# A recommender kernel whose chunks are contracted by a table of turns

**Profile.** How to read it: one execution, slowest core, us unless ns; L and a number is a source line. 1 busy time by engine, 2 the same in 40 slices (tenths; PEclk the granted TensorE clock), 3 DMA queues, 4 the chain that set the end, 5 groups by cost and what they waited for, 6 DMA issues and landing times.

```text
span 207.4 us, 7723 instructions
## 1 busy us (share of the span) xinstructions
PE 185.1 (89%) x3306; PEld 158.0 (76%) x3306; DVE 133.4 (64%) x445; ACT 116.4 (56%) x320; POOL 127.3 (61%) x150
## 2 busy tenths in 40 slices
PE   3799999944999999997999996959999679999995
PEld 2455554634889999997999885959998569989984
DVE  6710999999999999847565665748384779002300
ACT  2246878781909787736565654648463655024522
POOL 3777777887777777777777777777777750000000
PEclk9999999997599999998799999988999978999979
DMA  5998000000000001010001000000010000000000
GB/s 142 289 221 222 16 10 15 13 6 17 16 14 16 16 16 19 16 19 13 17 13 22 14 16 16 16 13 16 19 18 16 13 16 5 0 3 3 3 3 0
DMA packets 12486, 6.93 MB, mean 33 GB/s; under 512 B 3346, under 2 KB 12178, under 8 KB 12452
## 3 DMA queue, kind: packets, MB, share of 16 engines
q1 hardware_dynamic: 8356, 4.33, 9.1%
q0 software_dynamic: 4096, 2.11, 6.0%
HBM read 6.43 MB, written 0.00 MB: 31 GB/s over the span
## 4 chain that ended last, share of the span: by engine, by line
POOL 56%; issue 18%; PE 17%; DVE 4%; DMA 2%; ACT 1%; POOLq 1%
POOL rows L283 56%; PE psum L622 17%; DMA rows<-in_rows,idx 2%; DVE left_space L441 1%; DVE pairs L421 1%; POOLq L57 1%; DVE pairs L426 1%; DVE blocks L293 0%; ACT left_space L534 0%; DVE left_space L437 0%; DVE dense_t L294 0%; DVE start_row L291 0%; DVE stems L409 0%; ACT left_space L524 0%; ACT left_space L614 0%
## 5 line engine op out<-in xcount | busy, mean ns | idle before, releaser
L283 POOL DMA_INDIRECT rows<-in_rows,idx x128 | 126.1, 985 | 41.4 <-issue 38.7
L622 PE MATMUL psum<-blocks,pairs 64*64 64x64 f32 (+1 forms) x1536 | 39.4, 232 | 6.5 <-DVE w_space L437 4.0
L622 PEld LDWEIGHTS psum<-blocks,pairs 64*64 64x64 f32 (+1 forms) x1536 | 35.4, 145 | 12.4 <-issue 12.1
L409 DVE STREAM_TRANSPOSE stems<-rows 128x256 f32<-128x256 f32 x16 | 7.2, 448 | 39.5 <-DMA rows<-in_rows,idx 39.4
L622 PE MATMUL psum<-left_space,top 128*128 128x128 f32 (+1 forms) x144 | 22.6, 319 | 3.8 <-ACT left_space L528 3.3
L497 ACT COPY blocks<-stems 32x256 f32<-32x256 f32 x64 | 25.5, 399 | 0.6
L622 PE MATMUL psum<-w_rest,w_sb 128*128 128x400 f32 x64 | 23.5, 532 | 1.1 <-DVE w_rest L310 1.1
L421 DVE TENSOR_TENSOR pairs<-psum,stems 128x224 f32<-128x224 f32 (+6 forms) x112 | 23.9, 285 | 0.5
L622 PEld LDWEIGHTS psum<-left_space,top 128*128 128x128 f32 (+1 forms) x144 | 19.6, 217 | 5.8 <-ACT left_space L528 3.7
L488 ACT ACTIVATE stems<-stems 128x128 f32<-128x128 f32 x16 | 5.0, 310 | 33.4 <-DVE stems L409 28.3
L622 PEld LDWEIGHTS psum<-w_rest,w_sb 128*128 128x128 f32 x64 | 12.9, 203 | 11.6 <-issue 2.5
(11 more groups left out here) (81 smaller groups left out, 233.6 us busy)
## 6 DMA issues: line engine op xcount, KB each, us to landing
w_sb<-in_L_rec_W SPq DMA_DIRECT2D x4, 512.0 KB, 7.0
rows<-in_rows,idx POOLq DMA_INDIRECT x128, 2.3
top<-in_W_top SPq DMA_DIRECT2D x2, 512.0 KB
w_space<-in_L_rec_W SPq DMA_DIRECT2D x2, 256.0 KB, 3.2
w_sb<-in_L_rec_W SPq DMA_DIRECT2D x4, 128.0 KB, 6.2
ids_sb<-in_ids SPq DMA_DIRECT2D x1, 64.0 KB, 1.8
dense<-in_dense_ctx SPq DMA_DIRECT2D x1, 32.0 KB, 3.2
top_ctx<-in_W_top SPq DMA_DIRECT2D x1, 32.0 KB
```

Source lines behind the costliest of these rows:

```text
L283: pool.indirect_dma_start(rows[:, c % CT, j * D:(j + 1) * D], None, table, bass.IndirectOffsetOnAxis(idx[:, g:g + 1], 0)).then_inc(gathere ...
L409: nc.vector.transpose(stems[:, c % SLOTS, :, 0:F], rows[:, c % CT, :]).then_inc(stems_ready, 1)
L622: return nc.tensor.matmul(*args, **kw)
```

**Timings so far.**

| | before |
|---|---|
| median of 3 runs | 209.48 us (207.95 to 210.74) |
| profiled execution, its time | 209.19 us |
| profiled execution, its span | 207.4 us |
| TensorE busy | 185.1 us (89%) |
| DVE busy | 133.4 us (64%) |
| ACT busy | 116.4 us (56%) |
| GpSimd busy | 127.3 us (61%) |
| chain that ended last, shares | POOL 56%, issue 18%, PE 17%, DVE 4% |

**Computes.**

```python
e = stack([tbl_f[ids[:, f]] for f in range(32)], axis=1)      # 512 x 32 x 32
x, res = e, []
for W in (W0, W1):                                            # 1024 x 128, 4096 x 128
    z = einsum('bhd,bmd->bhmd', e, x).reshape(512, -1, 32)
    x = einsum('bpd,pj->bjd', z, W)
    res.append(x)
z = sum(concatenate(res, axis=1), axis=-1)                    # 512 x 256
h = concatenate([z, dense_ctx], axis=1)                       # 512 x 272
h = maximum(h @ W_top1 + b_top1, 0)
h = maximum(h @ W_top2 + b_top2, 0)
y = h @ W_top3                                                # 512 x 1
```

**Modification.** The pairing of chunks ends with tile 2: tile 3's four chunks are contracted one by one. A table says for every turn c what TensorE folds, which contractions (number, half) it makes and which tower step (tile, step) it runs ahead of forming chunk c. From turn 9 on the contractions stand closer to the chunk that was formed last; in turns 13 to 15 it is the chunk just before. From turn 7 on (`LATE`), DVE and ACT copy chunk c-1's sums ahead of turning and spreading chunk c, where before they copied behind it.

```diff
-NP = NC // 2
+NP = (T - 1) * CT // 2
+NA = NP + CT
...
+        TURNS = {
+            3: (None, [(0, 0)], None),
+            4: (None, [(0, 1)], None),
+            5: (0, [(1, 0)], None),
+            6: (None, [(1, 1)], None),
+            7: (1, [(2, 0)], (0, 0)),
+            8: (None, [(2, 1)], (0, 1)),
+            9: (2, [(3, 0), (3, 1)], (0, 2)),
+            10: (3, [(4, 0)], (1, 0)),
+            11: (None, [(4, 1)], (1, 1)),
+            12: (4, [(5, 0), (5, 1)], (1, 2)),
+            13: (5, [(6, 0), (6, 1)], (2, 0)),
+            14: (6, [(7, 0), (7, 1)], (2, 1)),
+            15: (7, [(8, 0), (8, 1)], (2, 2)),
+        }
+        LATE = 7
...
 # DVE
-            for c in range(3, NC - 1):
+            for c in range(3, NC):
+                if c >= LATE:
+                    save_far(c - 1)
                 turn_rows(c)
                 form_products(c)
-                save_far(c - 1)
-            save_far(NC - 2)
-            turn_rows(NC - 1)
-            form_products(NC - 1)
+                if c < LATE:
+                    save_far(c - 1)
             save_far(NC - 1)
...
 # ACT
-            for c in range(CT - 1, NC - 1):
-                n, half = divmod(c - CT + 1, 2)
-                t, step = divmod(c - 2 * CT + 1, CT)
+            for c in range(CT - 1, NC):
+                _, sums, tower = TURNS[c]
+                if c >= LATE:
+                    save_near(c - 1)
+                    if tower[1] == 0:
+                        save_x(tower[0])
                 for _ in form_blocks(c):
                     pass
-                save_near(c - 1)
-                if t >= 0 and step == 0:
-                    save_x(t)
-                if half:
-                    save_parts(n)
-                if t >= 0 and step < 3:
-                    tower_step(step, t)
-            save_near(NC - 2)
-            save_x(T - 2)
-            save_parts(NP - 2)
-            for step in range(2):
-                tower_step(step, T - 2)
-            for _ in form_blocks(NC - 1):
-                pass
-            save_parts(NP - 1)
+                if c < LATE:
+                    save_near(c - 1)
+                if tower and tower[1]:
+                    tower_step(tower[1], tower[0])
+                for n, step in sums:
+                    if step:
+                        save_parts(n)
+                if tower and not tower[1]:
+                    tower_step(0, tower[0])
             save_near(NC - 1)
-            tower_step(2, T - 2)
-            save_parts(NP)
+            save_parts(NA - 1)
             save_x(T - 1)
...
 # TensorE
-            for c in range(CT - 1, NC - 1):
-                n, half = divmod(c - CT + 1, 2)
-                t, step = divmod(c - 2 * CT + 1, CT)
-                if half == 0 and n:
-                    add_parts(n - 1)
-                sum_chunks(n, (half,))
-                if t >= 0 and step < 3:
-                    tower_step(step, t)
+            for c in range(CT - 1, NC):
+                add, sums, tower = TURNS[c]
+                if add is not None:
+                    add_parts(add)
+                if tower and tower[1]:
+                    tower_step(tower[1], tower[0])
+                for n, step in sums:
+                    sum_chunks(n, (step,))
+                if tower and not tower[1]:
+                    tower_step(0, tower[0])
                 form_chunk(c)
-            add_parts(NP - 3)
-            sum_chunks(NP - 2)
-            tower_step(0, T - 2)
-            add_parts(NP - 2)
-            tower_step(1, T - 2)
-            sum_chunks(NP - 1)
-            form_chunk(NC - 1)
-            add_parts(NP - 1)
-            tower_step(2, T - 2)
-            sum_chunks(NP)
-            add_parts(NP)
+            add_parts(NA - 2)
+            sum_chunks(NA - 1)
+            add_parts(NA - 1)
```

More of the change, by code:

```diff
@@ L526, in save_x @@
             def save_x(t):
-                act.wait_ge(x_summed, (t + 1) * 2 if t < T - 1 else NP + 1)
+                act.wait_ge(x_summed, (t + 1) * 2 if t < T - 1 else NA)
                 nc.scalar.copy(inter, ps_x).then_inc(x_saved, 1)
@@ L671, in sum_chunks @@
             def sum_chunks(n, steps=(0, 1)):
-                if n < NP - 1:
+                if n < NP:
                     c, width, own = 2 * n + 1, X2, slice(0, X2)
                 else:
-                    c, width = NC - 2 + n - (NP - 1), X
+                    c, width = n + NP, X
                     own = slice(c % 2 * X, (c % 2 + 1) * X)
@@ L703, in add_parts @@
                 pe.wait_ge(parts_saved, n + 1)
-                if n < NP - 1:
+                if n < NP:
                     t, own, adds = n // 2, slice(n % 2 * X2, (n % 2 + 1) * X2), fold2
                 else:
-                    c = NC - 2 + n - (NP - 1)
+                    c = n + NP
                     t, own, adds = T - 1, slice(c % CT * X, (c % CT + 1) * X), fold
```

**Forecast.** TensorE was taken to bound the end by work put off. Idle time and slow matmuls saved, less folds and short waits, were walked through the turns: chunk 15 near 180 us, 9 us off the span, 200.4 us, range 197 to 205.

**Outcome.** The edit saved 7.2% of the run time.

The changed kernel takes 193.52 us (median of 10 runs, 193.12 to 196.69), the kernel before 209.2 us beside it (median of 10). The ratio is 0.928, 95% interval 0.924 to 0.933: 7% faster.

The account below looks back on a forecast made before the run.

Parts of the forecast that it names:

- TensorE bounds the end, by work that it put off.: End of the kernel: TensorE is some 13 us behind, forming chunk 15 at 189.32 us though its rows are turned at 172.68.
- 8.0 us of idle time should go.: TensorE from 90 us on: waits of 3.3 us on the interaction's copy and 2.5, 1.2, 1.0 us on DVE's evictions go.
- Matmuls after idling ran slowly, an estimated 3 us more.: TensorE right after its waits: sixteen matmuls took 3.68 us against 2.05 later; an estimated 3 us more to gain.
- walking through the turns with these durations, chunk 15 starts near 180 us: Turns up to chunk 15: stepping through them with the profiled durations puts chunk 15's start near 180 us, from 189.32 us.
- Behind chunk 15 the last contraction and tower are unchanged.: End of the kernel, after chunk 15 starts: last contraction and tower stay as they were, leaving 9 us off the span.
- Two more folds and short waits: Cost on TensorE: two more folds of about 0.6 us, and short waits as contractions follow their chunk's copies at once.
- the strongest case against: Last seven turns: products wait for the previous chunk's evictions; 1.3 us new wait in each returns the gain, 209.5 us.

**Why the prediction was right in kind and wrong in size.**

Forecast were 200.4 us with a range of 197 to 205; measured were 193.52 us. The direction was right, the gain too small by 6.9 us.

**The main cause of the result.** TensorE does the same work after chunk 3's first matmul, some 128 us at full clock, and does it in 130.7 us where it took 146.7. It stands still 9.1 us less and is busy 6.9 us less, with slow matmuls gone; 1.6 us of the latter, in the last tower, are not clearly the change's. It takes both halves of the change: with TensorE's table of turns alone the kernel took 199.28 us (3.4% less than the kernel before beside it), with the early copies alone 205.05 us (1.0% less); the whole change took 193.5 us (6 to 7% less). That nothing but TensorE's work is left to set the pace is shown by 12.0 us of extra matmuls, which made the changed kernel 11.85 us longer and the kernel before only some 4 us.

**"TensorE bounds the end, by work that it put off."** Held. Chunk 15 is formed 3.6 us after its rows are turned, where it was 16.6 us.

**"8.0 us of idle time should go."** Held, a little small: TensorE's waits fell from 10.0 to 1.1 us. One reason given was wrong: the tower's first step already came behind the contractions at the two turns in question. The 3.3 us on the copy of the interaction went because ACT now makes it ahead of spreading the next chunk. With the early copies alone, both of those waits were gone under TensorE's old order.

**"Matmuls after idling ran slowly, an estimated 3 us more."** Right in kind, and less than half in size. Four slow stretches cost 6.7 us in that trace. The first three, 5.0 us, stand behind waits of 1.1 to 2.5 us, and matmuls put into those waits brought the full clock back: groups of 3.68, 2.81 and 1.99 us then took 2.05, 2.05 and 1.16. The Trainium skill (TensorE: Matmul & The Clock Gate, "A second HAM failure mode: psum-queue depth-cycling") says of another kernel that frequent short pauses between groups of matmuls make the clock fall and rise, and that throughput is lost in between. This trace agrees: a wait of 1.14 us stood ahead of 3.60 us at 0.53 of the clock. With those waits filled, a later wait for DVE's copies grew from 1.22 to 2.32 us, so in the old order not all that a full clock gives back reaches the end.

**The step that failed: the sizes behind "walking through the turns with these durations, chunk 15 starts near 180 us".** That was to be some 9.3 us sooner than before. Chunk 15 started at 176.60 us, 12.7 us sooner, although chunk 3 had started 1.3 us later than in the trace before. From chunk 3's first matmul to chunk 15's, before and then after (stretch, length, TensorE busy and its records, granted clock, DMA):

```profile
60.67:189.32 128.65, 119.25 (x2637) 0.96 0.08 14
```

```profile
62.01:176.60 114.59, 114.20 (x2774) 1.00 0.09 16
```

This stretch is 14.06 us shorter: 9.0 us of standing still (9.4 against 0.4 us) and 5.05 us of busy time, as much as the first three slow stretches cost. The walk gave 9.3 us. Of the 4.7 us that it missed, 1.0 is idle time (8.0 forecast), 2.0 the slow matmuls (3 forecast; of the terms it was furthest off), and 1.7 what the forecast's own 8.0 and 3, less its 9.3, leave as a price for folds and short waits; of that price one fold of some 0.6 us came, and it is inside the busy time. Off the whole span the profiles show 14.7 us where 9 were forecast, and the profiled execution, 194.55 us, is 1.0 us above the median.

How the walk was added up is not on record. One way to get it too long is to add the listed lengths of TensorE's groups, since they overlap: a group's length runs to its last matmul's end, and the next group starts ahead of that. One turn of the kernel after, chunk 8's first matmul to chunk 9's:

```profile
107.76 1.10 PE L639 MATMUL psum<-blocks,pairs 128*64 128x64 f32 x32
108.69 1.05 PE L639 MATMUL psum<-blocks,stems 128*64 128x128 f32 x16
109.67 1.16 PE L639 MATMUL psum<-blocks,pairs 64*64 64x64 f32 x64
110.76 0.66 PE L639 MATMUL psum<-fold,left_space 128*128 128x64 f32 x4
111.35 0.60 PE L639 MATMUL psum<-left_space,top 128*1 128x128 f32 x4
111.88 1.97 PE L639 MATMUL psum<-v_far,left_space 128*64 128x128 f32 x32
113.68 1.04 PE L639 MATMUL psum<-w_sb,left_space 128*64 128x128 f32 x16
114.55 1.04 PE L639 MATMUL psum<-v_square,left_space 128*64 128x128 f32 x16
115.42 3.66 PE L639 MATMUL psum<-v_near,left_space 128*64 128x128 f32 x64
118.92 1.10 PE L639 MATMUL psum<-blocks,pairs 128*64 128x64 f32 x32
```

The first nine lengths add up to 12.28 us; from start to start the turn takes 118.92 - 107.76 = 11.16 us. A sum of lengths is about a tenth too long: over the seven turns from chunk 8 to chunk 15 the groups list 77.5 us and take 68.8. That is more than the walk missed, so how much of its error is overlap stays open. The Trainium skill (Perfetto Trace Analysis, "Identifying the Most-Contended Engine") says that the busy share of matmuls is not a good measure of how close TensorE is to its roofline, because pipelined instructions look smaller in the trace. Added up, they look larger in these rows, 12.28 us for a turn of 11.16 us, and here the measurement decides.

**"Behind chunk 15 the last contraction and tower are unchanged."** It was 2.0 us shorter, for which the forecast had nothing. From chunk 15's first matmul to the end it was 18.1 us before (207.4 - 189.32) and 16.1 us after (192.7 - 176.60). Some 0.5 us is a tower step that now runs earlier, 1.6 us the last tower's matmuls, first before, then after:

```profile
199.18 5.47 PE L622 MATMUL psum<-left_space,top 128*128 128x128 f32 x32
```

```profile
186.17 3.84 PE L639 MATMUL psum<-left_space,top 128*128 128x128 f32 x32
```

That last part doesn't clearly belong to the change: with the same wait of about 0.5 us ahead of them these matmuls took 3.84 us in five of the eight profiles of this study and about 5.47 us in three.

**"Two more folds and short waits" as a price, and the strongest case against.** Both over-sized. The change adds one fold, not two (ten against nine), and all folds together grew by 0.5 us (5.9 to 6.4 us busy). The case against it was that copying and forming become one serial chain; the only wait in the last seven turns, where 1.3 us each would have given the gain back, is 0.39 us ahead of chunk 15.

**What to carry to other kernels.**

When an engine waits for copies that another engine has queued behind work on data not yet arrived, put the copies first, and give the waiting engine work meanwhile that it would else put off to the end; with either alone this kernel gained 1 to 3.4%, with both 6 to 7%. Size a re-ordering from start to start of the groups, not by adding their listed lengths. To learn whether an engine really has slack, add work to it: what it costs is read off directly.

**What the runs showed of the hardware.**

Waits of 1.1 to 1.2 us can bring TensorE's clock down, and need not. Behind 1.14 us of waiting the kernel before ran 3.60 us at 0.53 of the clock, and behind 1.18 us the table alone ran 4.54 us at 0.62. Behind 1.21 and 0.23 us, 28 us later in that same trace, the clock stayed full, as it did in the kernel before behind 1.22 and 1.03 us. Behind 3.20 us, in the kernel with the early copies alone, 5.53 us ran at 0.50. Why the same short waits sometimes cost the clock and sometimes not stays open, as does the last tower's 3.84 or 5.47 us.
